# SiLU of three prefix blocks built from Exp and Ln, with no SiLU table sessions in between

## The edit

For blocks 1, 2 and 3 the activation SiLU is replaced by six activations of a table that is loaded already, and six operations of VectorE. VectorE adds the bias to x in place, then writes max(x, -80) into the block's place in `dt`. ScalarE computes there exp(-x), then ln(1 + that), then exp(-that), which is the sigmoid. VectorE multiplies x by it. Half 0 is spread: bias and bound behind its taps, Exp and Ln behind the weights of the next unit (2, 8, 15), the last Exp and the product in the unit after (3, 9, 16). Half 1 has all three activations in the former SiLU unit (3, 10, 17). The two table loads around each session go. Block 0 and SiLU of z stay.

```diff
--- before.py
+++ after.py
@@ -66,6 +66,10 @@

 PROJECT = {1: (1, 0), 3: (1, 1), 7: (2, 0), 9: (2, 1), 14: (3, 0), 16: (3, 1)}
 SILU = {3: (1,), 10: (2,), 17: (3,)}
+BETWEEN = {2: 1, 8: 2, 15: 3}
+BETWEEN_2 = {3: 1, 9: 2, 16: 3}
+SIGMOID_STEPS = 3
+LOWEST = -80.0
 LOGITS = {4: 1, 11: 2, 18: 3}
 DT_X = {5: 1, 12: 2, 19: 3}
 AT_TURN_W = (21,)
@@ -288,6 +292,9 @@
         projected = sem("projected")
         fir = [sem(f"fir{half}") for half in range(NH)]
         xc_ready = sem("xc_ready")
+        x_biased = sem("x_biased")
+        x_bounded = sem("x_bounded")
+        sigmoid_steps = sem("sigmoid_steps")
         z_done = sem("z_done")
         z_ready = sem("z_ready")
         r_done = sem("r_done")
@@ -735,6 +742,18 @@
                 fn(xc[:, half, tokens(c)], moved(c, half, 0), ACT.Identity,
                    scale=fir_taps[:, half, 0:1]).then_inc(fir[half], 1)

+            def exp_minus_x(c, half):
+                act.wait_ge(x_bounded, NH * (c - 1) + half + 1)
+                e = dt[:, half, tokens(c)]
+                fn(e, e, ACT.Exp, scale=-1.0).then_inc(sigmoid_steps, 1)
+                act.wait_ge(sigmoid_steps, SIGMOID_STEPS * (NH * (c - 1) + half) + 1)
+                fn(e, e, ACT.Ln, bias=1.0).then_inc(sigmoid_steps, 1)
+
+            def sigmoid_x(c, half):
+                act.wait_ge(sigmoid_steps, SIGMOID_STEPS * (NH * (c - 1) + half) + 2)
+                e = dt[:, half, tokens(c)]
+                fn(e, e, ACT.Exp, scale=-1.0).then_inc(sigmoid_steps, 1)
+
             def silu_x(c, half):
                 act.wait_ge(fir[half], NTAP * (c + 1))
                 x = xc[:, half, tokens(c)]
@@ -801,12 +820,14 @@
                     act.wait_ge(wq, WQ_ABS - 1)
                     fn(q_m[:, 0:WCOLS], q_n[:, 0:WCOLS], ACT.Abs, scale=MAGIC).then_inc(wq, 1)
                 if n in PROJECT: first_tap(*PROJECT[n])
+                if n in BETWEEN:
+                    exp_minus_x(BETWEEN[n], 0)
+                if n in BETWEEN_2:
+                    sigmoid_x(BETWEEN_2[n], 0)
                 if n in SILU:
-                    nc.scalar.preload_act_table_set("silu_and_others")
                     for c in SILU[n]:
-                        silu_x(c, 0)
-                        silu_x(c, 1)
-                    exp_tables()
+                        exp_minus_x(c, 1)
+                        sigmoid_x(c, 1)
                 if n in LOGITS: log_exp(LOGITS[n])
                 if n == AT_TURN_U: keep_own_u()
                 if n in AT_TURN_W: keep_weights(2)
@@ -974,6 +995,20 @@
                     vec.wait_ge(fir[half], NTAP * c + tap)
                     V.scalar_tensor_tensor(x, moved(c, half, tap), fir_taps[:, half, tap:tap + 1], x,
                                            ALU.mult, ALU.add).then_inc(fir[half], 1)
+
+            def bound_x(c, half):
+
+                vec.wait_ge(fir[half], NTAP * (c + 1))
+                x = xc[:, half, tokens(c)]
+                V.tensor_scalar(x, x, conv_bias[:, half:half + 1], None, ALU.add).then_inc(x_biased, 1)
+                vec.wait_ge(x_biased, NH * (c - 1) + half + 1)
+                V.tensor_scalar(dt[:, half, tokens(c)], x, LOWEST, None, ALU.max).then_inc(x_bounded, 1)
+
+            def gate_x(c, half):
+
+                vec.wait_ge(sigmoid_steps, SIGMOID_STEPS * (NH * (c - 1) + half + 1))
+                x = xc[:, half, tokens(c)]
+                V.tensor_tensor(x, x, dt[:, half, tokens(c)], ALU.mult).then_inc(xc_ready, 1)

             def softplus(c, half):

@@ -1185,7 +1220,12 @@
                 if n % (2 * NH) == 0: keep_u_side(n // (2 * NH))
                 if n == AT_FIRST_DRIVE: scale_first_u((0, 1))
                 weigh(n)
-                if n in PROJECT: later_taps(*PROJECT[n])
+                if n in PROJECT:
+                    later_taps(*PROJECT[n])
+                    bound_x(*PROJECT[n])
+                if n in BETWEEN_2: gate_x(BETWEEN_2[n], 0)
+                if n in SILU:
+                    for c in SILU[n]: gate_x(c, 1)
                 if n in LOGITS:
                     c = LOGITS[n]
                     if c < SEG: keep_sides(c)
```

## The program it belongs to

```python
xz = x @ W_in
x_branch, z = jnp.split(xz, 2, axis=-1)
xc = lax.conv_general_dilated(x_branch.transpose(0, 2, 1), conv_w, ..., feature_group_count=D_INNER)
xc = _silu(xc + conv_b[None, :, None]).transpose(0, 2, 1)      # _silu(v) = v * sigmoid(v)
ssm = xc @ W_x                                                 # B, C and the logit of dt
dt = jax.nn.softplus(ssm[..., -1:] + dt_bias[None, None, :])
...
h = h * dA + (dtt * xt)[:, :, None] * Bt[:, None, :]           # the scan over 2048 tokens
...
y = (y + xc * D_param) * _silu(z)
return y @ W_out
```

## The kernel as it stood

| what | value |
|---|---|
| median of three runs | 186.44 us |
| the profiled execution's own time | 185.79 us |
| its span, slowest core | 183.8 us |
| busy: TensorE, VectorE, ScalarE, GpSimd | 164.6, 145.7, 133.0, 121.8 us |
| the 24 prefix units | about 20 to 108 us |
| block 1, SiLU on ScalarE with both table loads | 31.93 to 36.32 us |
| block 2, the same | 57.91 to 61.84 us |
| block 3, the same | 85.37 to 89.30 us |
| block 2, ScalarE: exponentials of unit 9, first tap of half 1 | from 52.16, from 54.89 us |
| block 3, TensorE's logit product begins, behind a wait for VectorE's copy of up_t | 89.12 us |

### One profiled run, no edit

One profiled execution on the slowest core, in us unless ns is written; L12 is line 12 of the kernel. 1 busy time (PEld: TensorE's weight loads), 2 busy tenths in 40 slices (PEclk: granted clock), 3 DMA queues, 4 the chain that ended last, 5 costly groups with the idle time before them and its releaser, 6 DMA issues. The chain is left out here.

```text
span 183.8 us, 2685 instructions; the slowest of 8 cores (182.3 to 183.8 us)
## 1 busy us (share of the span) xinstructions
PE 164.6 (90%) x910; PEld 73.4 (40%) x910; DVE 145.7 (79%) x223; ACT 133.0 (72%) x208; POOL 121.8 (66%) x112
## 2 busy tenths in 40 slices
PE   7899989979999899779779999899999996979991
PEld 2433333322341332231324326546665551734670
DVE  0397998499989399938396768999999998989953
ACT  2039796996769988549896989999999990244340
POOL 3204799529995727996129772999998994573263
PEclk9999999999999999999999999999999999999998
DMA  3493000000000000000007100367677580000001
GB/s 43 135 242 107 0 0 4 0 0 2 4 2 0 0 0 4 2 0 4 0 7 114 57 0 4 45 102 95 109 107 91 100 96 6 4 0 0 0 0 57
DMA packets 4844, 7.07 MB, mean 38 GB/s; under 512 B 672, under 2 KB 2272, under 8 KB 4832
## 3 DMA queue, kind: packets, MB, share of 16 engines
q1 hardware_dynamic: 4544, 6.67, 21.1%
q10 hardware_dynamic: 288, 0.25, 0.4%
HBM read 6.62 MB, written 0.29 MB: 38 GB/s over the span
## 5 line engine op out<-in xcount | busy, mean ns | idle before, releaser
L1268 POOL TENSOR_TENSOR weight<-weight,u_side 128x512 f32<-128x512 f32 (+1 forms) x24 | 43.5, 1823 | 22.2 <-ACT weight L776 12.6
L776 ACT ACTIVATE weight<-row_banks 128x1024 f32<-128x1024 f32 x48 | 46.6, 1023 | 9.5 <-PE row_banks L508 9.3
L1284 POOL TENSOR_TENSOR dt<-lag,xc 128x512 f32<-128x512 f32 x31 | 38.7, 1280 | 5.3 <-DVE lag L1068 4.7
L1048 DVE TENSOR_TENSOR weight<-weight,kd_banks 128x1536 f32<-128x1536 f32 (+1 forms) x24 | 35.2, 1480 | 4.0 <-ACT weight L776 4.0
L508 PE MATMUL row_banks<-a_diag,lag 32*128 32x512 f32 x192 | 35.8, 639 | 1.2 <-ACT weight L776 1.2
L580 PE MATMUL kd_banks<-dt,packed 128*128 128x512 f32 x62 | 29.0, 594 | 1.0 <-DVE dt L1090 1.0
L523 PE MATMUL kd_banks<-weight,b_sides 128*32 128x512 f32 x192 | 25.4, 603 | 3.1 <-POOL weight L1268 2.6
L1068 DVE TENSOR_TENSOR_SCAN lag<-weight,h,row_banks 128x512 f32<-128x512 f32 x22 | 26.7, 1255 | 0.0
L832 ACT ACTIVATE u_scaled<-u_tokens,b_tokens 128x256 f32<-128x256 f32 x54 | 22.9, 493 | 0.0
L823 ACT ACTIVATE weight<-dt,a_neg 128x512 f32<-128x512 f32 x32 | 21.1, 710 | 0.0
L975 DVE SCALAR_TENSOR_TENSOR xc<-kd_banks,packed,xc 128x512 f32<-128x512 f32 x24 | 17.9, 750 | 2.1 <-ACT xc L735 1.5
(11 more groups left out here) (152 smaller groups left out, 232.7 us busy)
## 6 DMA issues: line engine op xcount, KB each, us to landing
xc<-c_stage SPq DMA_DIRECT2D x16, 256.0 KB, 4.5
gate<-in_w_ffn SPq DMA_DIRECT2D x1, 560.0 KB, 5.7
pre_t<-in_x_pre SPq DMA_DIRECT2D x1, 512.0 KB, 7.7
pre_t<-in_x_pre SPq DMA_DIRECT2D x1, 257.5 KB, 5.2
seg_t<-in_x_seg SPq DMA_DIRECT2D x1, 257.5 KB, 5.8
x_res<-in_x_rows SPq DMA_DIRECT2D x1, 256.0 KB, 7.8
out<-out_rows SPq DMA_DIRECT2D x4, 64.0 KB, 1.6
w_in<-in_w_in ACTq DMA_DIRECT2D x1, 128.0 KB, 2.6
```

What stands on the lines that cost most here:

```text
L776: fn(weight[:, 2 * (n % N_RING) + two], row_banks[:, 2 * two:2 * two + 2].rearrange("p b t -> p (b t)"), ACT.Exp).then_inc(w_ready, 1)
L1048: V.tensor_tensor(w, w, by, ALU.mult).then_inc(v_weighted, 1)
L1268: G.tensor_tensor(w, w, by, ALU.mult).then_inc(p_weighted, 1)
L1284: G.tensor_tensor(prod_at(s, half), h_at(s, half), c_row_at(s), ALU.mult).then_inc(prod_ready, 1)
```

## Expected

No prefix engine was taken to be full; the chain making each block bounds the kernel. Block losses sum to 5.5 to 9.5 us, later waits give back 1 to 2: 192.3 us forecast, range 188.3 to 196.

## Measured

The kernel now needs 10.8% more time.

The kernel after took 206.78 us (median of 4 runs, 205.73 to 207.84) against 186.43 us before. The ratio is 1.1078 with an interval of 1.1033 to 1.1123: it is 20.3 us slower, and the forecast of 192.3 us (188.3 to 196) was far too low. The ratio and its interval are those of the three fast runs, without the one of 207.84 us, in which one die was slow.

The account below looks back on a forecast made before the run.

Parts of the forecast that it names:

- the kind of mechanism: Prefix: no engine full, units run as a ring of four engines; each block's chain decides and gets longer.
- the length of a TensorScalar: Bias and bound, 512 columns each: 0.4 to 0.8 us apiece, 0.8 to 1.6 us together.
- the push of half 0: Block 1: half 0's bound and activations hold ScalarE's weights of unit 3, pushing half 1's first tap some 1.5 us.
- The row of 0.61 us: Profile row of a 256-column TensorScalar beside GpSimd, from which the 512-column length of 0.4 to 0.8 us was taken.
- Half 1's own chain: Block 1, half 1: bias, bound, three activations and product take 3.3 to 4.1 us, not 0.75: 2.6 to 3.4 later.
- Block 1's logit product: Block 1: half 1's longer chain and half 0's push together make it 4 to 5 us later, an estimate.
- Block 2 and block 3: Block 2 loses 1.5 to 3 us by the longer chain; block 3, with slack before half 1, 0 to 1.5.
- A term that did not come: After the three blocks' losses, later waits were to give back 1 to 2 us.
- ScalarE's saving: Per block, ScalarE loses loads and SiLUs of 3.9 us, gains activations of 3.5 us; its work hardly falls.
- Each activation: Six added ScalarE activations per block, put at about 0.58 us each.
- The rival in the prediction: Slack hides half 0's waits, loads on the path in blocks 2 and 3: about 184 us; chance of faster 0.09.

## Afterwards

### Why the prediction was wrong

The direction and the kind of mechanism were right, the size was not: 5.9 us were forecast, 20.3 measured. Blocks 1 to 3 are the stretches of 512 tokens whose SiLU was changed, each made in two halves, 0 and 1. Times "from one block to the next" are between the starts of their logit products on TensorE.

- **The main cause.** Two added VectorE operations per half, the bias and the bound at -80, stand in the chain that makes each block. With both left out (the bias moved into the activation of the first tap) and everything else of the change in place the kernel took 193.67 us in place of 206.78: 13.1 of the 20.3 us. Added alone to the kernel before, with SiLU and its table loads kept, they cost 10.4 us (196.44 against 185.99). On cores that kept nearly all of TensorE's clock the 24 prefix units got 17.8 us longer with them (a kernel with more products by zero in TensorE's waits) and 5.95 without. Bias and bound were not measured apart.

- **The step that failed: the length of a TensorScalar, and with it the push of half 0.** The prediction put each of the two operations at 0.4 to 0.8 us, from a 256-column one that took 0.61 us beside GpSimd. Unheld they took 0.49 and 0.43 us. But beside a running GpSimd instruction they were held: they ended 0.28 to 0.29 us after it, and took up to 1.06 and 3.15 us. The row of 0.61 us was itself a sign: the same kind of operation with 256 columns took 0.34 us at its shortest in the kernel before, so part of the 0.61 was probably already a wait. In block 1 the forecast let half 0 push the first tap of half 1 by 1.5 us; it was pushed by 4.40. With one operand in PSUM, a form that was never held here, the push was 1.67 us. Half 1's own chain came out as forecast: 2.94 us longer, where 2.6 to 3.4 had been put down.

- **The rule behind it.** The Trainium skill, "SBUF — State Buffer", section "Who interferes with whom", says that a VectorE tensor_scalar from SBUF to SBUF can take the port pair it shares with GpSimd, that whoever starts first has it for the whole instruction, and that an operation with two SBUF inputs contends with GpSimd's reads. The trace agrees: the bound that began at 29.80 us, inside a GpSimd instruction from 29.45 to 32.66, ended at 32.95; an operation with one operand in PSUM took 0.69 us inside a GpSimd instruction of 1.27 us; and the product of two SBUF tensors took 0.68 us free and 2.58 us in its worst place.

- **How holds reach the end.** In block 1 half 0's bound ran from 29.80 to 32.95. It held up ScalarE, which works in order: the weights of unit 3 began at 34.17 where they had begun at 28.17 (0.36 us of it is a later start of the first unit). It held up VectorE's own weighing too, and so the taps of half 1, which ended 4.95 us later. Block 1's logit product began 7.89 us later than before, where the forecast said 4 to 5. With one operand in PSUM it was 5.64 us later, with that form's own 0.46 us in half 1's pair.

- **Holds are not the whole price of the pair.** In blocks 1 and 2 together, at full clock, 13.25 us were lost: 4.80 to activations and product, 5.15 to a pair in the PSUM form that was never held, 3.3 to holds (at most about 5.9, an estimate). Even unheld, a pair stands in the chain of both halves.

- **Block 2 and block 3 were sized too small.** Forecast were 1.5 to 3 and 0 to 1.5 us; measured, with next to no clock lost, 5.35 and 4.5 (from one block to the next, in the kernel with more products by zero in TensorE's waits). In block 2 half 1's bias and bound were held, 1.03 and 2.66 us in place of 0.49 and 0.43. In block 3 without the pair the loss was 1.15 us, within the forecast. With it half 0's bound took 2.46 us, and TensorE's turning of u, which waits for VectorE's weighing behind that bound, began at 98.89 just after the weighing ended (98.80). The slack at VectorE's copies was gone too: they stand behind the product on VectorE, and TensorE waited 2.98 us for the second.

- **A term that was missing: the clock.** Waits of 3.0 to 4.1 us left TensorE at the lower of its two levels: the logit product of block 2 took 3.76 us in place of 1.96. The cores' prefixes differ by up to 4.35 us by it (110.49 against 106.14), and the slowest core counts. It is a follow-on: with zero products in the waits one core had a clock of 0.997 and a prefix still 17.8 us longer, and the time fell only to 205.04 us.

- **A term that did not come.** The forecast had later waits give back 1 to 2 us. Over the eight cores the prefix got 19.3 us longer in the mean and the whole span 19.5: nothing came back.

- **What was right.** The pair was named as part of the path. That ScalarE's saving brings nothing was right and even too cautious: with the six table loads gone and the old chain kept the kernel took 186.10 us, a ratio of 0.9995. The six activations and the product, all dependent, cost 7.4 us by themselves (193.67 against 186.29; 5.95 on cores that kept the clock). Each activation took 0.63 us, not 0.58: that had been half of a merged row of two, which is shorter than twice one.

- **The rival in the prediction** (184 us, loads on the path in blocks 2 and 3) falls by the same run without loads. In the kernel before, SiLU of block 2 ended at 60.54 us, and TensorE was at its own zero products until 60.88.

### What to carry to other kernels

Before a saving is counted, look at what the consumer does when the producer is done: here 7.7 us of table loads were free, as in block 2 TensorE was still busy and in block 3 it waited for a copy, while in block 1 the load lay beside the taps. When a short VectorE operation from SBUF to SBUF is added beside a busy GpSimd, price it, by these traces, as its own length or the rest of the GpSimd instruction and 0.3 us, whichever is longer, at every place where it stands. Two forms of an added operation that avoided the hold here are one operand read from PSUM (0.69 us, never held) and a bias in the activation that reads the data anyway (0.78 us in place of 0.69 for the first tap). Removing the wait alone may bring little: with the pair in PSUM form the kernel still took 205.07 us, as the idle time moved to TensorE, which came back at the lower clock, and to the next held operation.

### What the runs showed of the hardware that was not expected

- Two VectorE operations in a row can each be held, by two GpSimd instructions in a row: the bias ended at 29.76 us, 0.29 behind one, and the bound waited out the whole of the next, which had begun at 29.45.
- The prefix runs the same to 0.02 us on all eight cores while the clock is full (marks 15.29, 41.08, 69.30 for the three logit products). The differences between cores that these traces show there come with the clock.
- With the same instructions at the same times cores can differ in the clock: in block 1 of the kernel with more zero products TensorE ran zero products for 2.75 us and then stood idle for 1.88 on every core, and the logit product behind it took 1.96 us on two cores and 2.47 to 3.56 on the six others.
